# Second attention's projection: low parts by a diagonal matmul and ScalarE, token groups prepared one further ahead, six maxima among the last group's tiles

## What was changed

The low part is no longer made on VectorE. A constant matrix `minus`, with -WSCALE on its diagonal, multiplies the high part and accumulates into the tile's own bank; ScalarE then writes what is left as the low part. Each tile has a bank of its own in C, so B is out of the ring. VectorE's order becomes normalise, statistics of the next group, split; TensorE turns the next group after the first tile (in group 0 after the second). The `maximum` of the attention is made a function of its own (`att_maximum`, same instructions), and its first six calls stand between the last group's tiles, 1, 1, 2 and 2 of them. GpSimd fills `minus` in an earlier stage.

```diff
-RING = 6
+HOISTED = (1, 1, 2, 2)
...
-        rings = [C[:, n * BANK:(n + 1) * BANK] for n in range(4)] + [B[:, n * BANK:(n + 1) * BANK] for n in range(2)]
+        rings = [C[:, n * BANK:(n + 1) * BANK] for n in range(TILES)]
...
 TensorE, qk
+                def less_high(g, j):
+                    pe.wait_ge(s["hi_done"], k["hi_done"] + g * (TILES - 1) + j + 1)
+                    src = QC[0][:, j * TOK + g * GTOK:j * TOK + (g + 1) * GTOK] if j < 2 else KC[0][:, g * GTOK:(g + 1) * GTOK]
+                    pe.matmul(rings[j], minus[:, :], src, start=False, stop=True,
+                              skip_group_check=True).then_inc(s["less_high"], 1)
...
+                def group(g, last):
+                    def early(j):
+                        if last:
+                            for n in range(sum(HOISTED[:j]), sum(HOISTED[:j + 1])):
+                                att_maximum(n)
+
+                    pe.wait_ge(s["xl_ready"], k["xl_ready"] + g * DC + DC)
+                    if last:
+                        pe.wait_ge(ones_in, 16 * BUFS)
+                        pe.wait_ge(causal_step, CAUSAL_STEPS)
+                    feature_tile(g, 0)
+                    if 0 < g and not last:
+                        transposes(k, g + 1)
+                    early(0)
+                    feature_tile(g, 1)
+                    less_high(g, 0)
+                    if g == 0:
+                        transposes(k, 1)
+                    early(1)
+                    feature_tile(g, 2)
+                    less_high(g, 1)
+                    early(2)
+                    value_tile(g)
+                    less_high(g, 2)
+                    early(3)
...
 TensorE, att
-                for n in range(UNITS + EARLY):
-                    maximum(n)
+                for n in range(sum(HOISTED), UNITS + EARLY):
+                    att_maximum(n)
...
 ScalarE, qk
+                def low(g, j):
+                    act.wait_ge(s["less_high"], k["less_high"] + g * (TILES - 1) + j + 1)
+                    dst = QC[1][:, j * TOK + g * GTOK:j * TOK + (g + 1) * GTOK] if j < 2 else KC[1][:, g * GTOK:(g + 1) * GTOK]
+                    nc.scalar.activation(dst, rings[j], ACT.Copy, scale=1 / WSCALE).then_inc(s["lo_done"], 1)
...
                 for g in range(GROUPS):
                     high(g, 0)
+                    if 0 < g < GROUPS - 1:
+                        split_high(k, g + 1, (g + 1) % 2)
                     high(g, 1)
-                    if g + 1 < GROUPS:
-                        split_high(k, g + 1, (g + 1) % 2)
+                    low(g, 0)
+                    if g == 0:
+                        split_high(k, 1, 1)
                     high(g, 2)
+                    low(g, 1)
                     value(g)
+                    low(g, 2)
...
 VectorE, qk
-                first_group(k)
                 statistics(k, 1)
-                for g in range(GROUPS):
-                    low(g, 0)
+                for g in range(1, GROUPS):
+                    normalise(k, g)
                     if g + 1 < GROUPS:
-                        normalise(k, g + 1)
-                    low(g, 1)
-                    if g + 1 < GROUPS:
-                        split_low(k, g + 1, (g + 1) % 2)
-                    low(g, 2)
-                    if g + 2 < GROUPS:
-                        statistics(k, g + 2)
+                        statistics(k, g + 1)
+                    split_low(k, g, g % 2)
...
 GpSimd
             def outward(k):
                 rsqrt(k.next, 0)
+                nc.gpsimd.memset(minus[:, :], 0.0).then_inc(minus_set, 1)
+                pool.wait_ge(minus_set, 1)
+                nc.gpsimd.affine_select(out=minus[:, :], in_=minus[:, :], compare_op=ALU.not_equal, fill=-WSCALE, base=0,
+                                        pattern=[[-1, P]], channel_multiplier=1).then_inc(minus_set, 1)
```

More of the change, by code:

```diff
@@ L178, in __init__ @@
         if kind == "qk":
-            n.update(tile_full=TILES * GROUPS, hi_done=(TILES - 1) * GROUPS, lo_done=(TILES - 1) * GROUPS, v_done=GROUPS)
+            n.update(tile_full=TILES * GROUPS, hi_done=(TILES - 1) * GROUPS, less_high=(TILES - 1) * GROUPS,
+                     lo_done=(TILES - 1) * GROUPS, v_done=GROUPS)
         if kind == "att":
@@ L277, in macaron_kernel @@
         identb = sb("identb", P, BF16)
+        minus = sb("minus", P, F16)
         stack = sb("stack", BAND, BF16)
@@ L334, in macaron_kernel @@
             "setup_step", "high_done", "pad_zeroed", "pad_ready", "v_pad", "k_zeroed", "out_done"))
-        band_zeroed, rows_set, ones_in, causal_step = (sem(k) for k in ("band_zeroed", "rows_set", "ones_in", "causal_step"))
+        band_zeroed, rows_set, ones_in, causal_step, minus_set = (sem(k) for k in ("band_zeroed", "rows_set", "ones_in", "causal_step", "minus_set"))
         band_in = [sem(f"band_in{n}") for n in range(BUFS)]
@@ L550, in qkv, with keys_of, queries_of, later @@
                 group(GROUPS - 1, 1, True)
+            def keys_of(h, b, at, n):
+                return KB[b][BAND * h:BAND * (h + 1), at:at + n]
+            def queries_of(h, b, at, n):
+                return QB[b][BAND * h:BAND * (h + 1), at:at + n]
+            def later(dst, at, h, g, rows, cols):
+                pe.matmul(bass.AP(dst.tensor, dst.offset + at + BAND * g, [dst.ap[0], [P, GT], [1, BAND]]),
+                          rows[BAND * h:BAND * (h + 1), g * P:(g + 1) * P],
+                          bass.AP(cols, BAND * h * BAND, [[BAND, BAND], [0, GT], [1, BAND]]),
+                          start=(g == 0), stop=False, skip_group_check=True)
+            def att_maximum(n):
+                use, (i, pair, u) = unit_use(n), unit(n)
+                b, dst = i % BUFS, slots[use % 2]
+                if n % UNITS == 0:
+                    pe.wait_ge(band_in[b], bands_landed(i))
+                if use > 1:
+                    pe.wait_ge(s["slot_free"], phases[7]["slot_free"] + use - 1)
+                if u == 0:
+                    parts = ((1, 0, P), (5, BANK, P))
+                elif u == 1:
+                    parts = ((2, 0, 2 * P), (6, BANK, 2 * P))
+                elif u == 2:
+                    parts = ((3, 0, 3 * P),)
+                elif u == 3:
+                    parts = ((7, BANK, 3 * P),)
+                elif u < 8:
+                    parts = ((u, 0, BANK),)
+                else:
+                    parts = [(qt, qt * P, P) for qt in range(GT * (u - 8), GT * (u - 7))]
+                    for g in range(GT):
+                        for h in range(2):
+                            later(dst[:, :], h * BANK, 2 * pair + h, g, later_rows, later_keys)
+                o = 0
+                for at, (qt, lo, w) in enumerate(parts):
+                    for h in range(2):
+                        mm = pe.matmul(dst[:, h * BANK + o:h * BANK + o + w],
+                                       queries_of(2 * pair + h, b, qt * P, P), keys_of(2 * pair + h, b, lo, w),
+                                       start=(u < 8 and at == 0), stop=True, skip_group_check=True)
+                    o += w
+                mm.then_inc(s["slot_full"], 1)
             def qk(k):
@@ L554, in qk, with tile_free @@
                 cols, kv = WIDE, KV1 * HD1
-                def tile_free(n):
-                    g, j = divmod(n - RING, TILES)
-                    if n < RING:
+                def tile_free(g, j):
+                    if g == 0:
                         return
                     if j < TILES - 1:
-                        pe.wait_ge(s["lo_done"], k["lo_done"] + g * (TILES - 1) + j + 1)
+                        pe.wait_ge(s["lo_done"], k["lo_done"] + (g - 1) * (TILES - 1) + j + 1)
                     else:
-                        pe.wait_ge(s["v_done"], k["v_done"] + g + 1)
@@ L566, in group @@
[L566 to L580, removed]
+                        pe.wait_ge(s["v_done"], k["v_done"] + g)
@@ new lines, in feature_tile @@
+                def feature_tile(g, j):
+                    XH, XL = XHL[g % 2]
+                    tile_free(g, j)
+                    for c in range(DC):
+                        for n, (p, w) in enumerate(((XH, Wh), (XH, Wl), (XL, Wh))):
+                            mm = pe.matmul(rings[j], w[:, c * cols + j * P:c * cols + (j + 1) * P], p[:, c * GTOK:(c + 1) * GTOK],
+                                           start=(c == 0 and n == 0), stop=(c == DC - 1 and n == 2))
+                    mm.then_inc(s["tile_full"], 1)
@@ new lines, in less_high, with value_tile @@
+                def less_high(g, j):
[3 more added lines that the diff above has]
+                              skip_group_check=True).then_inc(s["less_high"], 1)
+                def value_tile(g):
+                    XH, XL = XHL[g % 2]
+                    tile_free(g, TILES - 1)
@@ L584, in group @@
                                 at = c * cols + D + COPIES * kv
-                                mm = pe.matmul(dst[:, t * kv:(t + 1) * kv],
```

(40 more changed lines are left out.)

## What the kernel has to compute

```python
    x = x + 0.5 * _L0_ffn_ref(_layernorm(x), L0_ffn_w_fc, L0_ffn_w_proj)
    x = x + _L0_attn_ref(_layernorm(x), L0_attn_w_qkv, L0_attn_w_proj)
    x = x + 0.5 * _L0_ffn_ref(_layernorm(x), L0_ffn_w_fc, L0_ffn_w_proj)
    x = x + 0.5 * _L1_ffn_ref(_layernorm(x), L1_ffn_w1, L1_ffn_b1, L1_ffn_w2, L1_ffn_b2)
    x = x + _L1_attn_ref(_layernorm(x), L1_attn_wq, L1_attn_wk, L1_attn_wv, L1_attn_wo)
    x = x + 0.5 * _L1_ffn_ref(_layernorm(x), L1_ffn_w1, L1_ffn_b1, L1_ffn_w2, L1_ffn_b2)

def _L1_attn_ref(x, wq, wk, wv, wo):
    q = (x @ wq).reshape(bsz, seqlen, NH, HD).transpose(0, 2, 1, 3)
    k = (x @ wk)...; v = (x @ wv)...          # repeated NH // NKV times
    att = jnp.einsum('bhqd,bhkd->bhqk', q, k) / math.sqrt(HD)
    att = softmax(where(causal, att, -inf))
    y = jnp.einsum('bhqk,bhkd->bhqd', att, v)
    return y.transpose(0, 2, 1, 3).reshape(bsz, seqlen, NH * HD) @ wo
```

## Baseline

| What | Value |
|---|---|
| Median of three runs | 1033.72 us |
| The profiled execution, its span | 1032.9 us, 1031.2 us |
| Busy: PE, DVE, ACT, POOL | 849.5, 726.5, 638.2, 119.0 us |
| 450 to 459 us: PE busy, DVE busy, granted clock | 7.57 us, 6.11 us, 0.83 |
| 459 to 468 us: PE busy, DVE busy, granted clock | 5.97 us, 6.81 us, 1.00 |
| 468 to 477 us: PE busy, DVE busy, granted clock | 5.96 us, 6.02 us, 0.81 |
| 477 to 486 us: PE busy, DVE busy, granted clock | 6.21 us, 5.08 us, 1.00 |
| 486 to 496 us: PE busy, DVE busy, granted clock | 5.39 us, 9.47 us, 0.56 |
| 496 to 512 us: PE busy, DVE busy, granted clock | 9.85 us, 15.40 us, 0.50 |

### Its profile

How to read it: one execution, slowest core, us unless ns; L and a number is a source line. 1 busy time by engine, 2 the same in 40 slices (tenths; PEclk the granted TensorE clock), 3 DMA queues, 4 the chain that set the end, 5 groups by cost and what they waited for, 6 DMA issues and landing times.

```text
span 1031.2 us, 24545 instructions
## 1 busy us (share of the span) xinstructions
PE 849.5 (82%) x9844; PEld 501.3 (49%) x9844; DVE 726.5 (70%) x1140; ACT 638.2 (62%) x1210; POOL 119.0 (12%) x203
## 2 busy tenths in 40 slices
PE   2785667899887889876699999999989989887997
PEld 1453345676655555543234444444444444436554
DVE  5577666666644777766968888888888888404674
ACT  6882234555552886643157787788887788751665
POOL 3012360000000422200000000000000000001220
PEclk9899888999998999998559999999999999966999
DMA  8000000000000000002000000000000000000011
GB/s 286 0 1 1 0 1 1 2 0 0 0 2 1 3 1 0 1 1 57 6 2 18 18 18 18 18 18 19 21 19 18 23 8 2 2 1 1 1 41 41
DMA packets 16009, 17.28 MB, mean 17 GB/s; under 512 B 5360, under 2 KB 12016, under 8 KB 15920
## 3 DMA queue, kind: packets, MB, share of 16 engines
q1 hardware_dynamic: 15920, 16.01, 5.4%
HBM read 7.35 MB, written 2.10 MB: 9 GB/s over the span
## 4 chain that ended last, share of the span: by engine, by line
PE 54%; DVE 25%; ACT 11%; issue 5%; SPq 1%; POOL 1%; DMA 1%; DVEq 0%; ACTq 0%; POOLq 0%
PE C L671 13%; DVE NMP L1370 8%; PE C L655 7%; PE B L488 6%; PE C L474 4%; ACT work L1079 4%; PE A L724 3%; PE C L606 3%; DVE work L1266 3%; DVE bn L1221 3%; DVE X L1255 2%; ACT KT L1079 2%; PE C L776 2%; PE C L796 2%; PE A L458 2%
## 5 line engine op out<-in xcount | busy, mean ns | idle before, releaser
L1079 ACT ACTIVATE work<-C 128x512 f32<-128x512 f32 (+1 forms) x428 | 209.6, 561 | 90.9 <-PE C L655 90.8
L1370 DVE TENSOR_REDUCE NMP<-B 128x2 f32<-128x1024 f32 (+4 forms) x160 | 177.9, 1112 | 29.1 <-PE B L637 29.1
L1370 DVE TENSOR_REDUCE NMP<-A 128x2 f32<-128x1024 f32 (+4 forms) x160 | 177.8, 1111 | 19.9 <-PE A L637 19.3
L655 PE MATMUL C<-KA 32*128 32x128 f16 (+3 forms) x1152 | 168.4, 284 | 20.2 <-ACT work L1079 12.4
L655 PEld LDWEIGHTS C<-KA 32*128 32x128 f16 x1152 | 71.8, 95 | 137.9 <-ACT work L1079 84.8
L1079 ACT ACTIVATE KT<-C 128x512 f32<-128x512 f32 (+1 forms) x212 | 105.4, 559 | 32.8 <-PE C L655 32.7
L671 PE MATMUL C<-work,VG 128*32 128x128 f32 (+3 forms) x1536 | 113.7, 411 | 7.9 <-ACT OT L1066 6.3
L474 PE MATMUL C<-work,up_w 128*128 128x512 f16 x416 | 110.6, 388 | 5.4 <-DVE up_w L1619 3.9
L488 PE MATMUL B<-down_w,work 128*128 128x256 f16 x640 | 85.0, 277 | 33.1 <-DVE work L1266 32.4
L488 PEld LDWEIGHTS B<-down_w,work 128*128 128x128 f16 x640 | 60.5, 99 | 65.8 <-DVE work L1266 43.1
L1266 DVE TENSOR_TENSOR work<-work 128x512 f16<-128x512 f32 x80 | 63.2, 806 | 40.2 <-ACT work L993 40.1
(11 more groups left out here) (210 smaller groups left out, 1489.5 us busy)
## 6 DMA issues: line engine op xcount, KB each, us to landing
KA<-QA SPq DMA_DIRECT2D x48, 64.0 KB
KA<-QA SPq DMA_DIRECT2D x96, 32.0 KB
X<-x SPq DMA_DIRECT2D x4, 512.0 KB, 9.3
out<-X SPq DMA_DIRECT2D x4, 512.0 KB, 2.9
AH<-fc SPq DMA_DIRECT2D x1, 1024.0 KB, 8.6
AL<-down SPq DMA_DIRECT2D x1, 1024.0 KB, 10.6
KA<-NMT SPq DMA_DIRECT2D x64, 2.0 KB
VS<-qkv SPq DMA_DIRECT2D x1, 768.0 KB, 8.7
```

Source lines behind the costliest of these rows:

```text
L655: mm = pe.matmul(C[:, o:o + w], keys_of(h, b, kt * P, P), queries_of(h, b, qh * BANK + q, w), start=(n == 0 and SETS[x] not in DIAGONAL), ...
L1079: nc.scalar.activation(PR1[n % 3][:, h * BANK:h * BANK + w], C[:, st % 3 * BANK:st % 3 * BANK + w], ACT.Exp, scale=float(HD1) ** -0.5).the ...
L1370: nc.vector.tensor_reduce(dst, src, AX_X, ALU.max, negate=True).then_inc(s["slot_free"], 1)
```

## On the chip

New time over old: 0.9879, so faster.

The changed kernel took 1025.73 us, the median of 19 executions (1008.83 to 1034.87); the kernel before, measured beside it, 1033.2 us, also of 19 (1026.38 to 1036.06). The ratio is 0.9879 with a 95% interval from 0.9853 to 0.9905, which is 12.5 us less (9.8 to 15.2). Every ratio here leaves out the executions more than 1.5% above their kernel's shortest one, which is 10 of these 19 and none of before, so the ratio stands for the shorter executions and the medians stand for all.

A forecast was written before the change was run, and what follows sets the result against it. VectorE was taken to set the pace where the change acts. The first maximum 9.6 us earlier, less 1.1 us of gaps, moves the collection by 8.5 us, giving 1025.2 us, range 1022.5 to 1029.5.

The forecast's parts named there:

- The projection's groups: In the projection, without low parts on VectorE, each group should be bound by TensorE and take 6.4 us.
- The last group: At the projection's end: it begins near 471.5 us, two groups after the second, and its first tile ends near 472.8.
- The first maximum: After the last group's first tile: bands land near 473.5 us, TensorE waits under 1 us, VectorE starts near 474.1, not 483.68.
- The gaps of the tiles between the maxima: Between VectorE's first maxima in the last group: tiles open gaps of about 1.1 us, taken off the 9.6 us won.
- The collection: Iteration 0's maxima, collected at 505.03 us before, should be collected 9.6 - 1.1 = 8.5 us earlier.
- The rest of the attention should only shift: Behind the first collection: all attention follows from it, so the time saved is how much earlier it comes, 8.5 us.
- The way to a slower kernel: TensorE, held behind the bands, falls to low clock into the first scores; some 1039 us; chance of slower 0.04.

The follow-up runs named there:

- late fillers: The changed kernel plus 18 matmuls of 128x512, result unread, in iterations 14 and 15 of the attention; median 1017.47 us, ratio 0.9881.
- the changed kernel with fillers: The changed kernel plus unread matmuls behind opening maxima and from iteration 14's set 7 to the attention's end; four executions 1022.41 to 1027.86 us, three 1039.76 to 1041.73.

## Review

### Why the prediction was right up to the first collection and wrong behind it

The forecast was 8.5 us less: 1025.2 us, in a range of 1022.5 to 1029.5. By the ratio of the shorter executions the changed kernel is 12.5 us faster, which is 1021.2 us where the kernel before took 1033.72, below the range (eight of the nine executions behind this average 1022.4 us, the ninth took 1008.83). That the median of all executions, 1025.73, lies so near the forecast is luck: only two of 25 executions lie between 1024 and 1032 us, ten above and thirteen below.

The main cause of the measured outcome is two things together. The maxima of the attention's first iteration are collected 8.4 to 9.6 us earlier (495.43 and 496.60 us in two traced executions, 505.03 before); and from there on TensorE's clock, which is at half for some time in the kernel before as well, is at half for other lengths of time. In the traced execution of the changed kernel that took 1023.62 us, half clock ended 30 us after it began, not 58, which won another 8.6 us in the two iterations behind the first collection (50.14 us against 58.70), and a new half-clock stretch late in the attention took 7.4 us back. In the one that took 1032.99 us, half clock lasted 61 us and the late stretch was there as well; 2.0 and 7.4 us ate the lead of 9.6. Shown by the rows: each of these pieces, and that they sum to the spans. Not shown: what made three executions as short as 1009 us, since none of them has a trace. The pieces that other traces show (collection at 495.43, early iterations of 50.06, 325.65 in the middle, 39.13 without the late stretch, 98.5 to the end as with late fillers) add up to a span of 1008.8 us, an estimate, where these three have 1007.1 to 1008.4; so they may hold nothing new.

Point by point:

- The projection's groups were to be bound by TensorE at 6.4 us; they took 6.42 and 6.11. The last group was to begin near 471.5 us and began at 470.46. Right to 1 us.
- The first maximum was to wait under a microsecond for its bands and start near 474.1 us; it waited 0.35 and started at 472.77. Right; the forecast was 1.3 us late, since the band copies began at 465.30, not 466.
- The gaps of the tiles between the maxima were to cost 1.1 us; from first maximum to collection it took 22.66 us, 1.3 more than the 21.35 before. Right.
- The collection was to come 8.5 us earlier and came 8.4 to 9.6 earlier. Right. Both halves of the change carry it: with none of the six maxima among the tiles it was 6.1 us earlier (counted from the projection's start, where the whole change gives 9.2), and with the low parts back on VectorE and all else kept, 5.0.
- "The rest of the attention should only shift": everything behind the first collection was to come earlier by the same time, and a change of the clock there was put at nothing. This is the step that failed. It did only shift in the 13 middle iterations (325.5 to 325.7 us in every trace), but not in the first two and the last, where half clock ends and begins anew: in the changed kernel the first two took 50.14 or 60.67 us instead of 58.70, and the way from the last collection to the last write-out took 46.5 instead of 39.1. With the early maxima left out these places cost 9.5 us (5.4 early, 4.1 late), and a lead of 5.2 us ended as 4.7 us lost; with the low parts back on VectorE they gave 8.6 us, and a lead of 5.1 us ended as 13.8 us won, though the two kernels collect within 0.2 us of each other.
- The way to a slower kernel was half clock that reaches into the first scores, one iteration of which was to lose more than is won and end near 1039 us. Half clock in the first scores is real, but the kernel before already had it (iterations of 29.6 and 29.1 us instead of 25.0), so a change can win its price as well as lose it. The price was 4.5 us for a first iteration that was all at half clock (25.1 to 29.6), and nothing where half clock ended 15 us into it. In the second iteration it was 4.1, 6.0 and 9.5 us for some 10, 16 and 27 us at half clock (in the kernel before, the changed kernel's execution of 1032.99 us, and with no early maxima among the tiles, where the iteration took 34.5 us). So a long stretch does cost more than the 8.5 us forecast, and with no early maxima the kernel did end slower, at 1036.6 us; the changed kernel itself never took longer than 1034.87. The prediction priced half clock on one side only and gave the end a range of 7 us, where executions of the changed kernel spread over 26.

That the late stretch comes from thin work on TensorE is shown in part: with 18 matmuls added there that nobody reads, the clock stayed up for 25 us behind the last collection, and no execution lay above 1030 us. In the traces of the changed kernel TensorE was busy for 3.72 of the last 4.5 us ahead of the fall, and for 3.73 in the same place of the kernel before, with the same 41 matmuls, and there the clock did not fall. Nor did it in the same 4.5 us with the low parts back on VectorE (3.72) or with no early maxima (3.72). So that lull allows the fall and does not settle it. The windows of TensorE, first of the kernel before:

```profile
889.20:893.70 4.50, 3.73 (x41) 1.00 0.02 2
```

and of the changed kernel, where the next stretch is already at half clock:

```profile
881.70:886.20 4.50, 3.72 (x41) 1.00 0.02 2
886.20:906.70 20.50, 19.25 (x191) 0.50 0.01 2
```

The early half clock of one program ended at 541 us in one execution and at 511 in the other, and the work was the same up to the earlier end: in the 14.87 us behind the first collection (to 510.30 and 511.47 us) TensorE ran 129 matmuls at 0.50 in either trace and was busy for 11.51 and 11.50 us; then the clock rose in the one and stayed low in the other. So nothing that TensorE did in these 15 us tells the two apart. The Trainium skill, in "TensorE: Matmul & The Clock Gate" (Part 1: The HAM clock gate), says that the gate judges activity in windows that run freely, so that one kernel can show a different number of matmuls at the low clock from run to run. The two traces agree with that; that the windows' position is the reason here is not shown.

What stays open is why the early stretch is short in some executions and long in others, and why the changed kernel has the short one often (at least 10 of 25 executions lie where it puts them) and the kernel before hardly ever (one of 53 below 1032 us). An earlier first collection is not the reason by itself, as the two kernels with equal collections show.

### What to carry to other kernels

Where the clock is at half in some stretches, read the change's worth at the first event that all later work follows (here 9.1 and 9.2 us), and then ask at each lull behind it whether the clock can rise or fall elsewhere; such a place can be worth as much as the change itself (here 8.6 us won in one and 7.4 lost in another). When a kernel's executions fall into groups, take two traces of the same kernel apart at the same events: here the pieces that agreed to a tenth of a microsecond were the schedule's, and the others went with the clock. Judge a version by its executions and not by one profile, and don't take the faster of two versions to be the better schedule before the clocks are compared.

### What the hardware showed that was not expected

- The same program on the same stretch got a clock of 0.50 for 61 us in one execution and for 30 us in another, and its executions lay between 1008.83 and 1034.87 us, 2.5% apart. The Trainium skill's page "TensorE: Matmul & The Clock Gate" (Part 1) puts the penalty of the warm-up ramp, for modeling, at under 1% of a typical kernel's span. That figure does not cover what happened here: the stretches lie in the middle of the kernel, a single one made a difference of 10.5 us of 1030 (60.67 less 50.14), and the executions differ by more.
- Work that keeps TensorE busy did not by itself bring the clock back: from 508 to 555 us of the changed kernel with fillers it was busy for 45.44 of 47 us at 0.50 throughout.
- Half clock did not cost in proportion to its length: 15 us of it at the start of the first iteration behind the collection cost nothing (25.1 us, as in the middle of the attention), all of that iteration 4.5 us, and 27 us in the next iteration 9.5.
- Replacing a half-clock stretch by idle work need not pay: 18 matmuls in the last iterations stood where the stretch had been and cost nearly the same (45.5 against 46.5 us to the last write-out, 39.1 where neither is there).
